# Block-quantised gated block: hid and proj rounded by an added shift, accumulating and transposing DMAs, layer norms applied on GpSimd

**Trace summary.** How to read it: one execution, slowest core, us unless ns; L and a number is a source line. 1 busy time by engine, 2 the same in 40 slices (tenths; PEclk the granted TensorE clock), 3 DMA queues, 4 the chain that set the end, 5 groups by cost and what they waited for, 6 DMA issues and landing times.

```text
span 156.2 us, 1900 instructions; the slowest of 8 cores (150.9 to 156.2 us)
## 1 busy us (share of the span) xinstructions
PE 123.6 (79%) x697; PEld 74.8 (48%) x697; DVE 117.2 (75%) x200; ACT 80.8 (52%) x108; POOL 15.7 (10%) x42
## 2 busy tenths in 40 slices
PE   4859069999999978797696481299999995699990
PEld 4759057557848656565363130134444441245640
DVE  2333042179969999997899799579999999999633
ACT  3160133427663997979999950788999200000000
POOL 1124803015301204000000000000000000000000
PEclk9987965999999999999999999659999999559999
DMA  3669999999998200000000000000000000510007
GB/s 44 210 203 364 286 319 317 343 324 322 357 340 315 97 0 0 2 4 0 0 0 4 0 0 0 0 0 0 0 0 4 0 0 2 208 61 0 0 0 269
DMA packets 5480, 17.16 MB, mean 110 GB/s; under 512 B 992, under 2 KB 1248, under 8 KB 4576
## 3 DMA queue, kind: packets, MB, share of 16 engines
q1 hardware_dynamic: 4896, 16.78, 32.2%
q10 hardware_dynamic: 576, 0.27, 0.6%
HBM read 14.95 MB, written 2.10 MB: 109 GB/s over the span
## 4 chain that ended last, share of the span: by engine, by line
DVE 41%; PE 24%; ACT 16%; DMA 8%; issue 5%; POOL 3%; ACTq 1%; DVEq 0%; POOLq 0%
PE ps_o L417 8%; DMA fc_bias<-b_fc_dram 8%; DVE hq L818 7%; PE ps_h L360 6%; ACT projT L537 5%; PE ps_o L373 4%; DVE projT L706 4%; ACT hid L513 3%; DVE x L836 3%; ACT habs L523 3%; DVE projT L763 3%; DVE xmax L669 2%; DVE habs L782 2%; DVE hmax L785 2%; DVE projT L732 2%
## 5 line engine op out<-in xcount | busy, mean ns | idle before, releaser
L391 PE MATMUL ps_h<-xqT,fcT 128*128 128x512 bf16 x96 | 25.5, 399 | 12.8 <-ACT hid L513 12.8
L417 PE MATMUL ps_o<-projT,hq 128*128 128x512 bf16 (+1 forms) x128 | 29.3, 381 | 0.0
L391 PEld LDWEIGHTS ps_h<-xqT,fcT 128*128 128x128 bf16 x96 | 8.8, 101 | 24.4 <-issue 16.6
L523 ACT ACTIVATE habs<-hid 128x1024 bf16<-128x1024 bf16 x16 | 17.0, 1085 | 6.8 <-DVE hmax L780 6.8
L417 PEld LDWEIGHTS ps_o<-projT,hq 128*128 128x128 bf16 x128 | 13.0, 102 | 14.0 <-issue 1.3
L818 DVE TENSOR_TENSOR hq<-hid,hinv 128x1024 int16<-128x1024 f32 (+2 forms) x14 | 19.2, 1370 | 0.1
L360 PE MATMUL ps_h<-norm,ctx 128*128 128x256 f32 (+1 forms) x80 | 18.4, 397 | 0.7 <-ACT norm L490 0.7
L339 PE MATMUL ps_t<-eye,fc_raw 128*128 128x128 f32 x64 | 15.3, 281 | 3.1 <-ACT xqT L490 1.3
L360 PEld LDWEIGHTS ps_h<-norm,ctx 128*128 128x128 f32 x80 | 15.6, 235 | 3.3 <-ACT norm L490 1.1
L513 ACT ACTIVATE hid<-ps_h,fc_bias 128x512 f32<-128x512 f32 x24 | 16.0, 708 | 0.0
L373 PE MATMUL ps_o<-ctx,act 128*128 128x512 f32 x32 | 14.4, 594 | 0.0
(11 more groups left out here) (87 smaller groups left out, 182.9 us busy)
## 6 DMA issues: line engine op xcount, KB each, us to landing
fc_raw<-w_fc_dram SPq DMA_DIRECT2D x3, 1024.0 KB, 20.1
x<-x_dram SPq DMA_DIRECT2D x8, 256.0 KB, 13.6
ctx<-cols_dram SPq DMA_DIRECT2D x4, 512.0 KB, 13.4
ctx<-rows_dram SPq DMA_DIRECT2D x4, 512.0 KB, 16.3
proj_front<-w_proj_dram SPq DMA_DIRECT2D x2, 1024.0 KB, 24.4
proj_tail<-w_proj_dram SPq DMA_DIRECT2D x2, 1024.0 KB, 28.0
out_dram<-x SPq DMA_DIRECT2D x7, 256.0 KB, 2.1
fc_raw<-w_fc_dram SPq DMA_DIRECT2D x2, 512.0 KB, 15.4
```

The costliest lines, as they stand in the source:

```text
L391: mm = pe.matmul(hidden_bank(g, t), fcT[:, k, t * P:(t + 1) * P], xqT[:, k, TOK * g:TOK * (g + 1)], start=(k == 0), stop=(k == KT - 1))
L417: mm = pe.matmul(result_bank(GT * g + m, at), hq[g][:, t, m * P:(m + 1) * P], projT[:, t, at], start=False, stop=(last and t == tiles[-1]))
L523: nc.scalar.activation(habs[:, c % RING, 2 * k:2 * k + 2, :], upper(hid[g][:, t:t + 2, :]), ACT.Abs).then_inc(habs_ready, 1)
```

**Timings so far.**

| What | Value |
|---|---|
| device time, three executions | 158.79, 159.31, 161.49 us, median 159.31 |
| span of the profiled execution, slowest core (core 7); its own device time is not recorded apart | 156.2 us |
| span of the other cores | 150.9 to 155.8 us |
| busy: TensorE, VectorE, ScalarE, GpSimd | 123.6 (79%), 117.2 (75%), 80.8 (52%), 15.7 us (10%) |
| norms applied by ScalarE: x2n (L508), first norm (L496) | 8 x 810 ns = 6.1 us busy, 4 x 808 ns = 3.0 us busy |
| ScalarE copies of the turned x (L490, xqT) | 4 x 1028 ns, 4.1 us |
| HBM read, written | 14.95 MB, 2.10 MB |

**Computes.**

```python
def block_quant(v, m_bits, bk):          # m_bits 3, blocks of 32 along the contracted dimension
    vb = v.reshape(*lead, K // bk, bk)
    amax = max(abs(vb), axis=-1, keepdims=True)
    e = floor(log2(maximum(amax, tiny)))
    scale = exp2(e - m_bits)
    return (round(vb / scale) * scale).reshape(v.shape)

def lowprec_linear(x, w, b):
    return einsum('bsk,nk->bsn', block_quant(x, 3, 32), block_quant(w, 3, 32)) + b

h   = einsum('eth,efh->etf', layernorm(x), ctx)
x   = x + tanh(g_xattn) * einsum('etf,efh->eth', gelu_tanh(h), ctx)
hid = gelu_exact(lowprec_linear(layernorm(x), w_fc, b_fc))
x   = x + tanh(g_ffn) * lowprec_linear(hid, w_proj, b_proj)
```

**Modification.**

- hid is rounded by one addition: 1.5 x 2^(7-3) times the block's power of two is added and the sum is stored as bf16, which rounds it. The shift stays in the operand; its share of the projection (shift times the row sum of proj over the hidden index) is taken off by one more matmul for each result tile, `take_off_shift`. The row sums come from GpSimd (`sum_rows`).
- For hid of group 0, VectorE does the first quarter; the rest is filled with the shift, and a DMA that accumulates adds hid (f32) into it.
- proj is filled with its shift, accumulating DMAs add the raw weights, and VectorE subtracts the shift again.
- x is transposed by DMA instead of TensorE and ScalarE.
- Both layer norms are applied on GpSimd, but for the first two tiles of norm 1.
- The bias of proj is added to x by an accumulating DMA, already gated, and no longer by a matmul. Group 1's results have banks of their own (the four that fc used); group 0's results are scaled by ScalarE and added to x by accumulating DMA.
- The gates are loaded as one row and spread by a matmul. Loads, turns, and the order of work on all engines are written out anew; proj's tree runs in a buffer of its own. fc of group 0 uses four PSUM banks, not two.

The load queue after, in order: fc 0, x tile 0, x 7, cols 1, x 2, x 1, cols 0, fc 1, x 3, rows 3, fc 2, x 5, rows 0, x 4, fc 3, proj 0, fc 4, proj bias, rows 1, x 6, proj 2, cols 3, cols 2, rows 2, fc bias, proj 1, proj 3. VectorE's order from the last x on: `x_rounded(3)`, `hidden_max(0, 0)`, `(0, 1)`, `proj_rounded(0)`, `hidden_max(0, 2)`, `(0, 3)`, `hidden_shift(0)`, `fill_with_shift()`, `round_hidden(0, 0)`, `proj_rounded(1)`, `hidden_max(1, 0..3)`, `hidden_shift(1)`, `round_hidden(1, 0..7)`, `residual2(4..7)`. ScalarE has gelu 0 to 10 of group 1 ahead of its first magnitudes of group 1.

```diff
+TURNS = [("xn", 0), ("xn", 1), ("fc", 0), ("fc", 1), ("xn", 2), ("xn", 3), ("xn", 4), ("fc", 2), ("xn", 5),
+         ("fc", 3), ("xn", 6), ("xn", 7), ("fc", 4), ("fc", 5), ("fc", 6), ("fc", 7), ("fc", 8), ("fc", 9),
+         ("fc", 10), ("fc", 11), ("fc", 12), ("fc", 13), ("fc", 14), ("fc", 15)]
 TURN = {step: n for n, step in enumerate(TURNS)}
 ROUNDS = [[(0, 4), (4, 8), (8, 12), (12, 16)],
-          [(0, 1), (1, 2), (2, 3), (3, 4), (4, 6), (6, 8), (8, 10), (10, 12), (12, 14), (14, 16)]]
-BIAS_ROWS = (0, 64, 96)
+          [(0, 1), (1, 2), (2, 4), (4, 6), (6, 8), (8, 10), (10, 12), (12, 16)]]
+ROUNDS_VECTOR = 1
...
-        def hidden_bank(g, t):
-            n = t % (2 if g == 0 else FC_RING)
+        def hidden_bank(t):
+            n = t % FC_RING
             return ps_h[:, n, :] if n < 2 else ps_t[:, n - 2].rearrange("p k n -> p (k n)")
-        def result_parts(m):
-            return [slice(0, D)] if m < MT - 1 else [slice(0, D // 2), slice(D // 2, D)]
-        def result_bank(m, at):
-            return ps_h[:, 0, at] if m == MT - 1 and at.stop == D else ps_o[:, m % GT, at]
...
+        def result_bank(m):
+            return ps_o[:, m, :] if m < GT else hidden_bank(m - GT)
...
+            def turn_x(b):
+                sp.wait_ge(xq_ready, b + 1)
+                sp.dma_start_transpose(xqT[:, MB * b:MB * (b + 1)].rearrange("p m k n -> p (m k) n"),
+                                       xq[:, MB * (b % RING):MB * (b % RING + 1), :].rearrange("p m d -> p (m d)")
+                                       ).then_inc(xqT_in[b], 16)
+            def store(m):
+                if m < GT:
+                    sp.wait_ge(y_added[m], 16)
+                else:
+                    sp.wait_ge(y_vector, m - GT + 1)
+                sp.dma_start(out_dram[m // MB, :, m % MB, :], x[:, m, :]).then_inc(y_out[m], 16)
+            load_fc(0)
             load_x(0)
+            load_x(7)
+            load_cols(1)
+            load_x(2)
+            load_x(1)
             load_cols(0)
-            load_x(1)
+            load_fc(1)
+            load_x(3)
+            load_rows(3)
+            load_fc(2)
+            load_x(5)
             load_rows(0)
-            load_cols(1)
-            load_fc(0)
+            load_x(4)
+            load_fc(3)
+            load_proj(0)
+            load_fc(4)
+            load_proj_bias()
             load_rows(1)
-            load_x(2)
+            load_x(6)
+            load_proj(2)
+            load_cols(3)
             load_cols(2)
-            load_fc(1)
             load_rows(2)
-            load_x(3)
-            load_cols(3)
-            load_fc(2)
-            load_rows(3)
-            load_fc(3)
...
-            def norm2(b):
+            def norm1(m):
+                pool.wait_ge(rstd1_ready, MB + m // MB)
+                if m >= RING * MB:
+                    pool.wait_ge(turned, TURN["xn", m - RING * MB] + 1)
+                nc.gpsimd.tensor_scalar(xn[:, m % (RING * MB), :], x[:, m, :], mv1[:, m, 0:1], rstd1[:, m:m + 1],
+                                        ALU.subtract, ALU.mult).then_inc(xn_pool, 1)
...
+            def norm2(m):
+                b = m // MB
                 pool.wait_ge(rstd2_done, b + 1)
-                if b < X2N_SCALAR:
-                    pool.wait_ge(negated2, b + 1)
-                    nc.gpsimd.tensor_tensor(shift2[:, at], shift2[:, at], rstd2[:, at], ALU.mult).then_inc(stat2_ready, 1)
-            def split_bias(n):
-                at = slice(BIAS_ROWS[n], P)
+                if b >= RING:
+                    pool.wait_ge(xint_done, b - RING + 1)
+                nc.gpsimd.tensor_scalar(x2n[:, m % (RING * MB), :], x[:, m, :], mv2[:, m, 0:1], rstd2[:, m:m + 1],
+                                        ALU.subtract, ALU.mult).then_inc(x2n_ready, 1)
+            def add_proj(c):
+                pool.wait_ge(pfill_done, c // 2 + 1)
+                pool.dma_start(projT[:, :, DC * c:DC * (c + 1)], proj_raw[c], accum_op=ALU.add).then_inc(psum_in[c // 2], 16)
+            def sum_rows(half, n):
+                cut, at = HT >> (n + 1), slice(2 * DC * half, 2 * DC * (half + 1))
                 if n == 0:
+                    pool.wait_ge(proj_ready, half + 1)
+                    pool.wait_ge(xint_done, B)
+                    nc.gpsimd.tensor_tensor(psums[:, :, at], projT[:, :cut, at], projT[:, cut:, at],
+                                            ALU.add).then_inc(sums_done[half], 1)
...
+            def add_hidden(n):
+                at = slice(*ROUNDS[0][n])
+                pool.wait_ge(hq_filled, 1)
+                pool.dma_start(hq[0][:, at, :], hid[0][:, at, :], accum_op=ALU.add).then_inc(hq_added[n], 16)
...
+            def add_bias(g):
+                pool.wait_ge(bias_ready, 1)
+                pool.wait_ge(x2n_ready, MT)
+                pool.dma_start(x[:, GT * g:GT * (g + 1), :], proj_bias[:].unsqueeze(1).broadcast_to([P, GT, D]),
+                               accum_op=ALU.add).then_inc(bias_in, 16)
+            def add_result(m):
+                pool.wait_ge(y_scalar, m + 1)
+                if m == 0:
                     pool.wait_ge(bias_in, 32)
-                else:
-                    left = bias_rest if n > 1 else proj_bias
...
+            add_proj(0)
+            rstd_2(3)
+            norm2(6)
+            norm2(7)
+            add_bias(1)
+            add_bias(0)
+            add_proj(3)
+            add_proj(2)
+            sum_rows(0, 0)
+            sum_rows(0, 1)
+            add_hidden(1)
+            add_hidden(2)
+            sum_rows(0, 2)
+            add_hidden(3)
+            sum_rows(0, 3)
+            sum_rows(1, 0)
+            sum_rows(1, 1)
+            sum_rows(1, 2)
+            sum_rows(1, 3)
+            add_result(0)
+            add_result(1)
+            add_result(3)
...
+            def spread_gates():
+                pe.wait_ge(tanh_done, 1)
+                pe.wait_ge(ones_ready, 1)
+                pe.matmul(ps_o[:, 1, :2], ones[:], tanh_row[:], start=True, stop=True).then_inc(spread_done, 1)
...
             def fc(g, t):
                 if t == 0:
-                    pe.wait_ge(copied, TURN["xq", 2 * g + 1] + 1 if g == 0 else len(TURNS))
+                    pe.wait_ge(xqT_in[2 * g], 16)
+                    pe.wait_ge(xqT_in[2 * g + 1], 16)
                 if g == 0:
                     pe.wait_ge(copied, TURN["fc", t] + 1)
                     if t == 0:
                         pe.wait_ge(act1_ready, B)
-                if g == 0 and t >= 2:
-                    pe.wait_ge(gelu_done, t - 1)
-                elif g == 1 and t < 2:
-                    pe.wait_ge(gelu_done, HT + t - 1)
-                elif t >= FC_RING:
-                    pe.wait_ge(gelu_done, HT + t - FC_RING + 1)
+                    if t == 2:
+                        pe.wait_ge(copied, max(TURN["xn", MT - 1], TURN["fc", HT - 1]) + 1)
+                if HT * g + t >= FC_RING:
+                    pe.wait_ge(gelu_done, HT * g + t - FC_RING + 1)
                 for k in range(KT):
-                    mm = pe.matmul(hidden_bank(g, t), fcT[:, k, t * P:(t + 1) * P], xqT[:, k, TOK * g:TOK * (g + 1)],
+                    mm = pe.matmul(hidden_bank(t), fcT[:, t, k, :], xqT[:, GT * g:GT * (g + 1), k, :],
                                    start=(k == 0), stop=(k == KT - 1))
                 mm.then_inc(h_ready, 1)
-            def start_projection(g):
-                if g == 0:
-                    pe.wait_ge(x2_ready, MT)
-                    pe.wait_ge(part_done, len(BIAS_ROWS))
-                    pe.wait_ge(rows_ready, len(BIAS_ROWS))
-                for m in range(GT):
-                    if g > 0:
-                        pe.wait_ge(y_vector, m + 1)
-                    for at in result_parts(GT * g + m):
-                        pe.matmul(result_bank(GT * g + m, at), add_rows[:], bias_rows[:, at], start=True, stop=False)
-            def project(g, n):
-                pe.wait_ge(hq_ready, len(ROUNDS[0]) * g + n + 1)
+            def take_off_shift(g, m):
+                pe.wait_ge(wsum_ready, 2)
+                if g == 1:
+                    pe.wait_ge(hshift_done, G)
+                    pe.wait_ge(gelu_done, G * HT)
+                pe.matmul(result_bank(GT * g + m), hshift[g][:, m * P:(m + 1) * P], wsum[:], start=(g == 1), stop=False)
+            def project(g, n, m):
                 if g == 0 and n == 0:
                     pe.wait_ge(proj_ready, 2)
+                    pe.wait_ge(x2_ready, MT)
+                if g == 0 and n >= ROUNDS_VECTOR:
+                    pe.wait_ge(hq_added[n], 16)
+                else:
+                    pe.wait_ge(hq_ready, ROUNDS_VECTOR * g + n + 1)
                 tiles = range(*ROUNDS[g][n])
                 last = n == len(ROUNDS[g]) - 1
-                for m in range(GT):
-                    for at in result_parts(GT * g + m):
-                        for t in tiles:
```

(209 more changed lines are left out.)

620 lines of the change are left out of this document (306 added, 314 removed).

**Effect.** The edit cost 9.6% of the run time.

| What | Before | After |
|---|---|---|
| device time, median | 160.32 us | 175.34 us |
| ratio after to before | | 1.096 (95% interval 1.084 to 1.107): slower |
| span of the profiled execution, slowest core | 156.2 us | 173.6 us |
| TensorE, VectorE, ScalarE, GpSimd busy | 123.6, 117.2, 80.8, 15.7 us | 115.7, 105.1, 72.9, 81.0 us |
| first scores start | 22.56 us | 18.02 us |

In some executions of several of these kernels, the one before among them, part of the cores show a lower granted TensorE clock and take 5 to 10 us longer; the ratios leave such slow executions out, the medians do not.

What follows compares the result with a forecast made beforehand. Limits in turn: late bias loads and GpSimd's bias split, nearly always busy VectorE and ScalarE, then the projection. 159.3 - 4 - 4 - 13 + 2 gave 140; with 2 us for new stalls, 142 us, range 131 to 155.

Steps and rivals of the forecast that it cites:

- Taking the bias split off GpSimd: Start of the kernel, ahead of the scores: about 6 us won, 4 kept because context rows for the mix load late.
- ScalarE loses 13 us of norms and copies: Applied norms and copies of turned x leave ScalarE, 6.1 + 3.0 + 4.1 us; about 4 lies where ScalarE limits.
- VectorE is relieved of some 20 us: Passes over hid and proj give way to fills and a subtraction: some 20 us less VectorE work, 13 on the path.
- Transposing and accumulating DMAs show by 2 us: Transposing DMAs and hid's accumulating DMAs, which TensorE awaits before group 0 can close: 2 us of added time shows.
- The row sums fit beside the first projection matmuls: At the projection's start, GpSimd's row sums should fit beside the matmuls; a 32x512 f32 tensor_tensor there takes 1.15 us.
- The strongest way to the other side: DMAs over 10 us and GpSimd delaying group 1's x: proj-to-group-0 chain waits 20 us more, about 163 us; slower 0.07.

**Why the prediction was wrong.**

**The main cause.** The kernel became slower, from 160.3 to 175.3 us, since x comes late to the fc matmuls: their first block of group 1 (the second half of the tokens) starts at 123.7 us, not at 100.4. Two things delay it. The load queue was put in an order in which x tile 6 lands at 42 us, with VectorE's later work behind it, and context rows of batch 1 at about 44 us (seen with x tile 6 moved up). And the layer norms went to GpSimd, at 2.2 us a tile, where VectorE needs 0.53 and ScalarE needed 0.81. The queue is the larger one: put in the order of use, with nothing else changed, it brought that block to 106.9 us and the cores at an undisturbed clock to spans of 156.2 to 158.0 us, against at most 156.2 us in the kernel before and 171.3 to 173.6 us on the same cores (2 to 5) of the changed one. With x tile 6 alone loaded early the kernel took 165.7 us; with the norms alone put on VectorE 164.9 us; with the queue in the order of use, the norms on VectorE and proj rounded without accumulating DMAs, 145.8 us. So with these three set right, what is left of the rewrite is a gain of 14.4 us; how much of it is owed to a queue that isn't the one of the kernel before either was not tried.

Point by point, as the prediction put it:

- *Taking the bias split off GpSimd wins about 6 us at the start, of which 4 are kept, as context rows come late in the queue.* The first scores did start 4.5 us earlier (18.0 against 22.6 us). But this was the step that failed most: it priced the late loads at 2 us, and they cost some 15 us, by what the queue in the order of use wins. VectorE works in order, and the first residual was placed behind the statistics of tiles 6 and 7; when tile 6 landed at 42.0 us, VectorE had stood still for 12.4 us and the first residual started 13 us later than before. The load order was in the diff, and how fast the queue runs was in the profile of before: 14.95 MB read, and about 320 GB/s once under way, as its row shows (one number for each fortieth of the span):

```profile
GB/s 44 210 203 364 286 319 317 343 324 322 357 340 315 97 0 0 2 4 0 0 0 4 0 0 0 0 0 0 0 0 4 0 0 2 208 61 0 0 0 269
```

So some 35 us for tile 6 (an estimate: 10.2 MB up to and with it in the queue, and 3 us until the first load is issued) could have been worked out; it landed at 42.0.

- *ScalarE loses 13 us of norms and copies, 4 of it on the path.* ScalarE's busy time did fall, by 7.9 us net. This step failed too, as the term for the engine that took the norms was missing from the sum. They are 14 tiles and 30.5 us on GpSimd, in the chain from the first x to the last, and VectorE waited 16.0 us for them in the second norm alone. A price could be had from the profile: GpSimd took 1.15 us for a tensor_tensor of 512 elements in each of 32 partitions, which for 14 tiles makes 16 us, an estimate that is half of what was measured, but not nothing. The prediction used that row for the row sums and not for the norms.
- *VectorE is relieved of some 20 us, 13 on the path.* The estimates of its pieces were close: proj's fill and subtraction took 8.1 us (forecast 8), the fill of hid 1.8 us (forecast 3), and the passes over hid fell from 29.9 to 11.7 us. The busy time fell by 12.1 us only, 117.2 to 105.1, in the main since its instructions were stretched beside GpSimd's: the maxima over 128x1024 of hid took 20.1 us, against 9.7 before. From the first fc block of group 1 on, 55.9 us became 49.9 us, a gain of 6.0 us, and there TensorE is busy nearly throughout. What the relief is worth ahead of that block lies hidden under the late x. The reason given, that VectorE and ScalarE are nearly always busy, holds for 72 to 88 us of the kernel before (84% and 99%); in 97 to 110 us both stood idle for a fifth of the time.
- *Transposing and accumulating DMAs show by 2 us.* The last transposing DMA took 13.0 us to land, against 7.0 us with the accumulating DMAs of proj taken away. That kernel was 2.3 us faster, VectorE's 6.6 us of extra work included. So the size was off, and contention with proj's DMAs is a small cause. But even the fastest kernel starts its first fc block of group 1 only when the last transposing DMA has landed, 7.1 us after its issue; what the turn by TensorE would take there was not tried.
- *The row sums fit beside the first projection matmuls.* For TensorE they did: the last sum ended at about 149.1 us, and its first reader started at 150.3 without a wait. Left out was that GpSimd's additions stretch VectorE's maxima, as above.
- *The strongest way to the other side*, slow DMAs and GpSimd delaying the x of group 1, named one of the two causes and gave 163 us, and some of the DMAs did take over 10 us (13.0 the last transposing one, 11.4 to 25.8 those that add the weights of proj, 6.0 to 10.8 those of hid). It lacked the load order, it put the 20 us between proj and group 0's projection, where TensorE had no such wait, and it was given too small a chance (0.07 for slower).

That the kernel took 145.8 us with both causes and proj's DMAs taken out, near the 142 us forecast, doesn't bear the forecast out: it is another kernel, with VectorE doing the norms and four passes over proj in place of a fill, and with a load queue that neither kernel had. Of its gain over the kernel before, 5.8 us of span lie ahead of the first fc block of group 1 and 6.5 behind it, where the forecast counted 17 us for the relief of VectorE and ScalarE alone.

How the causes add up: alone, the early x tile 6, the norms and proj give 9.6, 10.5 and 2.3 us, 22.4 in sum, and together 18.8 us, as the late context rows of batch 1 then hold up the mix; ordering the rest of the queue gives another 10.8 us on top. With the whole queue ordered, nothing is left over: by the start of the first fc block of group 1, the queue alone wins 16.8 us, the norms 10.3 and proj 1.6, 28.7 in sum, and together 29.1. Not shown is how much of the norms' share is GpSimd's slower tiles, and how much is that VectorE is no longer stretched beside them.

**What to carry to other kernels.**

Read a new load order as a timetable: add up the bytes ahead of each tensor at the rate that the profile shows, and ask which in-order engine stands behind the one that lands last. Work moved to an engine that was only 10% busy is not free when it lies in the chain; price it on that engine, from the nearest row of it, before counting what its old engine wins. And split a changed span at a milestone that both traces have, as the first matmul of the second half: it tells at once which half to explain.

**What the runs showed of the hardware.**

VectorE and GpSimd stretch each other. Two norms on GpSimd took 4.1 us as a rule, and 8.3 us in the kernel where VectorE added raw weights and shift of proj in the same stretch (two passes, 4.5 us). A maximum over 128x1024 bf16 took VectorE 0.69 us in the kernel before and 4.42 us beside GpSimd's bf16 addition of 4.42 us, and an operation over 128x32 values 2.35 us while GpSimd issued the accumulating DMAs of proj; with those DMAs taken away the latter took 0.18 us. The Trainium skill, page "SBUF — State Buffer", section "Who interferes with whom", states that a VectorE instruction with two SBUF inputs contends with a GpSimd instruction that reads SBUF, and that the port pair which the two share is locked by one of them at a time. The trace agrees for the maximum, which started 0.55 us behind the addition and ended 0.55 us behind its end, close to the 0.69 us that it takes alone.

A norm on GpSimd (subtract and multiply, both by a value for each partition, 128x512 f32) took 2.07 us at the least; its multiplication of proj's bias by one such value and addition of a constant, over the same shape, took 0.69 us. Whether the second such value makes the difference was not tried.

The four accumulating DMAs of proj, 512 KB of bf16 each written in pieces of 128 elements, took 11.4 to 25.8 us to land. The kernel has 13,316 packets under 512 bytes with them and 5,060 without them. The accumulating DMAs of hid, with longer pieces, took 9.2 us in the median for the same 512 KB.

With only the load queue changed, half of the cores (0, 1, 6 and 7) ran their matmuls at a granted clock of 0.81 in the busy stretches from 50 us on (read at 50 to 80, 114 to 126 and 140 to 150 us), and took 166 us where the others, with 1.00 there, took 157 us. The projection's 128x512 matmuls took 435 to 438 ns there, against 377 to 379 ns. A granted clock of 0.81 lies between the two levels of 1.2 and 2.4 GHz. What brings it on was not found.
